# Another order of each engine's work in a step: rows turned first in the sum by source, z's sums ahead of q times k in the attention

### What is the reference?

```python
# layer 2: attention over the edges; 4 heads of 16; _L1_gnn_ref
q, k, v = feats @ Wq + bq, feats @ Wk + bk, feats @ Wv + bv
score = exp(clip(sum(k[src] * q[dst], axis=-1) / sqrt(64), -5.0, 5.0))
wv = segment_sum(v[src] * score[..., None], dst)
z = segment_sum(score, dst)
wv = wv / (z[..., None] + 1.0)
h = feats @ Wf + bf + wv @ Wo + bo
h = h + layernorm(h) * gamma + beta
x = layernorm(x + h)
# layer 3: sum by source; _L2_gnn_ref
out = segment_sum(x[dst], src)          # msgs = x[edge_index[1]], summed by edge_index[0]
x = layernorm(x + out)
```

### What does the change do?

In `spread`, TensorE's step is reordered: the chunk's rows are turned right behind the first transpose of x, and the turning back of the sums and the first centring move ahead of the second half's products. ScalarE copies the first half of x ahead of the root and places the sums ahead of the next tile's part of x. In `attention`, VectorE sums z's squares first, then multiplies q with k, and only then spreads the own rows and finishes a chunk. There the float row number is kept instead of a 0/1 flag; the compare moves into the instruction that used the flag, and the cast to integers is done once at the end.

```diff
@@ attention
-        lone = sb("src_lone", [P, CHUNKS * CT])
+        row = sb("src_row_float", [P, CHUNKS * CT])
...
-                dve.tensor_scalar(lone[:, i * CT:(i + 1) * CT], pB[:, CT * WZ:CT * WZ + CT], float(ROWS), None, ALU.is_ge)
-                dve.tensor_copy(g["src_row"][:, i * CT:(i + 1) * CT], pB[:, CT * WZ:CT * WZ + CT])
+                dve.tensor_copy(row[:, i * CT:(i + 1) * CT], pB[:, CT * WZ:CT * WZ + CT])
...
-                out_links(dve.tensor_tensor(st[:, 3, 3 * CT:4 * CT], st[:, 3, 3 * CT:4 * CT], lone[:, i * CT:(i + 1) * CT], ALU.mult))
+                out_links(dve.scalar_tensor_tensor(st[:, 3, 3 * CT:4 * CT], row[:, i * CT:(i + 1) * CT], float(ROWS), st[:, 3, 3 * CT:4 * CT], ALU.is_ge, ALU.mult))
...
                     sum_runs(n + 1)
+                if chunk(n - 1):
+                    sum_z_squares(n - 1)
+                if chunk(n + 2):
+                    multiply(n + 2)
                 if chunk(n + 3):
                     spread_own(n + 3)
                 if chunk(n - 2):
                     finish(n - 2)
-                if chunk(n + 2):
-                    multiply(n + 2)
-                if chunk(n - 1):
-                    sum_z_squares(n - 1)
+            dve.tensor_copy(g["src_row"][:, :], row[:, :])
@@ spread, TensorE
                 if tile(n + 1):
                     turn_d(n + 1, 0)
+                if chunk(n + 1):
+                    turn(n + 1)
                 if tile(n):
                     products_d(n, 0)
                 if tile(n + 1):
                     turn_d(n + 1, 1)
-                if chunk(n + 1):
-                    turn(n + 1)
+                if chunk(n):
+                    turn_back(n)
+                if tile(n + 1):
+                    centre_d(n + 1, 0)
                 if tile(n):
                     products_d(n, 1)
-                if chunk(n):
-                    turn_back(n)
-                for a in range(2):
-                    if tile(n + 1):
-                        centre_d(n + 1, a)
+                if tile(n + 1):
+                    centre_d(n + 1, 1)
@@ spread, ScalarE
             for n in range(-1, STEPS + 1):
+                if tile(n + 1):
+                    copy_x(n + 1, 0)
                 if n >= 0:
                     root.root(act, n + 1)
-                for a in range(2):
-                    if tile(n + 1):
-                        copy_x(n + 1, a)
+                if tile(n + 1):
+                    copy_x(n + 1, 1)
+                if chunk(n):
+                    place_sums(n)
                 if tile(n + 2):
                     part_x(n + 2)
-                if chunk(n):
-                    place_sums(n)
```

### What does the profiler show before the change?

The page is one execution under the profiler, slowest core; times in us unless marked ns, Lnnn a source line. Parts: engine busy times, 40 slices in busy tenths (PEclk is TensorE's granted clock), DMA queues, the critical chain, the costliest instruction groups (busy, mean ns, idle before and its releaser), DMA issues. The chain is left out here.

```text
span 4024.1 us, 43231 instructions
## 1 busy us (share of the span) xinstructions
PE 2585.8 (64%) x12369; PEld 1824.3 (45%) x12369; DVE 2726.1 (68%) x5827; ACT 1509.3 (38%) x2672; POOL 2541.6 (63%) x2554
## 2 busy tenths in 40 slices
PE   6888888877887589999957777762222235433332
PEld 4555555543444345555546666651222234422221
DVE  6776555578886478778836776767999978733333
ACT  4555555545555345445524444431222212100000
POOL 4445444437777646666547777747777657677777
PEclk9999899976555567667759999985555555555555
DMA  3545444432222212222223343326667647411111
GB/s 123 190 163 170 162 163 163 163 121 64 64 63 65 68 47 74 70 71 71 63 65 121 119 127 117 123 100 216 224 225 236 228 159 231 154 39 37 38 37 29
DMA packets 256065, 479.09 MB, mean 119 GB/s; under 512 B 94546, under 2 KB 142004, under 8 KB 242902
## 3 DMA queue, kind: packets, MB, share of 16 engines
q1 hardware_dynamic: 173190, 375.37, 27.3%
q0 software_dynamic: 81536, 100.77, 10.6%
q10 hardware_dynamic: 1104, 0.20, 0.0%
HBM read 274.20 MB, written 204.95 MB: 119 GB/s over the span
## 5 line engine op out<-in xcount | busy, mean ns | idle before, releaser
L2108 POOL DMA_INDIRECT h_rows<-H,src_row x392 | 377.8, 964 | 176.2 <-issue 108.8
L866 POOL DMA_INDIRECT ends<-in_norm_x,dst_edge x196 | 192.7, 983 | 351.1 <-DMA messages<-ends 305.2
L2152 PE MATMUL pT<-ident,h_scaled 128*64 128x128 f32 x392 | 104.0, 420 | 430.7 <-DVE h_scaled L2306 430.7
L1370 POOL DMA_INDIRECT XA<-x_rows,scat_down_x x196 | 195.1, 996 | 208.5 <-DVE x_rows L1649 156.0
L2166 PE MATMUL pW<-w_biased,running 65*128 65x64 f32 x1176 | 278.1, 418 | 47.9 <-DVE running L2298 45.0
L2152 PE MATMUL pT<-ident,x_src 128*64 128x128 f32 x196 | 51.9, 420 | 399.3 <-DVE x_src L2325 399.3
L1761 POOL DMA_INDIRECT XA<-sum_rows,scat_src x196 | 227.0, 1158 | 129.0 <-ACT sum_rows L1870 83.8
L2166 PEld LDWEIGHTS pW<-w_biased,running 65*128 65x128 f32 x1176 | 265.1, 330 | 84.4 <-DVE running L2298 81.8
L2306 DVE TENSOR_TENSOR h_scaled<-h_rows,pR 128x256 f32<-128x256 f32 x98 | 40.3, 411 | 356.2 <-DMA h_rows<-H,src_row 356.2
L2152 PEld LDWEIGHTS pT<-ident,h_scaled 128*64 128x64 f32 x392 | 57.4, 170 | 452.1 <-DVE h_scaled L2306 444.9
L880 POOL DMA_INDIRECT rec<-messages,edge_id x196 | 197.4, 1007 | 94.2 <-issue 56.1
(11 more groups left out here) (390 smaller groups left out, 8048.0 us busy)
## 6 DMA issues: line engine op xcount, KB each, us to landing
XA<-fill_tile SPq DMA_DIRECT2D x50, 1024.0 KB
x_and_sum<-XA SPq DMA_DIRECT2D x50, 1024.0 KB, 4.8
T<-y SPq DMA_DIRECT2D x50, 528.0 KB
x_tile<-T SPq DMA_DIRECT2D x50, 528.0 KB
x_turned<-in_x_turned SPq DMA_DIRECT2D x50, 512.0 KB
X2B<-y SPq DMA_DIRECT2D x50, 512.0 KB
x_dense<-X2B SPq DMA_DIRECT2D x50, 512.0 KB, 6.4
out<-y SPq DMA_DIRECT2D x50, 512.0 KB, 5.0
```

The lines of the kernel that those rows point to most:

```text
L866: pool.indirect_dma_start(ends[:, b, t, ND:XS], None, g["in"]["norm_x"], bass.IndirectOffsetOnAxis(g["dst_edge"][:, col], 0)).then_inc(got ...
L1370: pool.indirect_dma_start(halves(g["XA2"]), bass.IndirectOffsetOnAxis(g["scat_down_x"][:, col], 0), xr[:, b, t, :], None, bounds_check=2 * ...
L2108: pool.indirect_dma_start(hs[:, b, t, :], None, H12[k], bass.IndirectOffsetOnAxis(g["src_row"][:, col], 0)).then_inc(got_h[k][b], 16)
L2152: last = pe.transpose(pT[m % 2][0:H, t * P:(t + 1) * P], src[:, c % 2, t, :], g["ident"][:, :])
```

### What were the times without the change?

| | before |
|---|---|
| median of 3 runs | 4021.84 us (4014.72 to 4027.99) |
| profiled execution, its own time | 4026.22 us |
| span in its trace | 4024.1 us |
| PE (TensorE matmul) busy | 2585.8 us, 64% |
| DVE (VectorE) busy | 2726.1 us, 68% |
| ACT (ScalarE) busy | 1509.3 us, 38% |
| POOL (GpSimd) busy | 2541.6 us, 63% |
| granted TensorE clock, mean | 0.705 |

### Faster or slower?

New time over old: 0.977, so faster.

The changed kernel takes 3929.3 us (median of 4 runs, 3917.4 to 3932.55) against 4021.39 us before (4 runs, 4014.72 to 4027.99): a ratio of 0.977, 95% interval 0.9751 to 0.9789, or 92 us less. The profiled execution took 3926.22 us, its span is 3923.8 us.

The account below looks back on a forecast made before the run. GpSimd was to bound the sum by source at 10.65 us a step, and the loop from centred z to h's squares the attention; 4022 - 55 (sum by source) - 6 (attention) = 3961 us, range 3930 to 3992.

Parts of the forecast that it names:

- 55 us from the sum by source: Sum by source: 49 steps going from 11.78 to 10.65 us each, a gain of 55 us.
- 6 us from the attention: Attention: multiplying earlier takes away part of TensorE's 14.0 us of waiting for q times k, a gain of 6 us.
- The main cause: Sum by source: VectorE's scan loses its 1.93 us wait a step for turned rows, leaving VectorE 9.9 us.
- The step that failed there: Sum by source: once VectorE's wait goes, GpSimd binds at 10.65 us a step, counted over all 49 steps.
- The step that failed in the attention: Attention: TensorE 93% busy at clock 0.71; VectorE's later work lies beside the loop from centred z to h's squares; 6 us.
- The rival: Sum by source: TensorE's clock falls to 0.71, its 9 us a step become 12.4, kernel near 4050 us; slower given 0.05.

### Why was the prediction too small on both stages?

The forecast was 3961 us: 55 us from the sum by source, 6 us from the attention. The direction was right, and the kernel gained 92 us, 31 more, just outside the range given.

**The main cause, as forecast.** In the sum by source, VectorE's scan waited 1.93 us in each step for rows that TensorE turned only behind a transpose that waited for ScalarE's copy, which stood behind the root of the variance VectorE had just written. The change broke that loop: the wait fell from 85.1 us in 44 scans to 2.7 us in 43, and the stage from 576.6 to 507.1 us from its first to its last y. The forecast left VectorE a step of 9.9 us with the wait taken away; undisturbed steps take 9.84. What carries it is the copy's place: with ScalarE's first copy of x moved ahead of the root and all else in the stage as before, it takes 507.8 us. With TensorE's new order and the copy left behind the root it takes 519.4 us. The forecast named both moves and did not see that the first suffices, and that turning the rows first adds nothing to it (507.1 us with both).

**The step that failed there: 49 steps at GpSimd's pace of 10.65 us.** The forecast let GpSimd, which issues four gathers and four scatters of rows a step, set the pace once VectorE's wait was gone. It does become the limit: with one scatter in four left out, the steps are 9.84 us nearly to the end and the stage takes 476.5 us. But the forecast put that limit on every step. GpSimd begins with four chunks gathered ahead, 16 issues; at its real pace (451.7 us for 328 issues, 1.38 us each) this is a lead of 22 us, of which a step of 9.84 us uses 8 x 1.38 - 9.84 = 1.2 us. By this estimate the lead lasts 18 or 19 steps, and the changed kernel has 17 steps of 9.84 us from its first y to its first long step. The pace itself was mis-sized the other way: 11.0 us for eight issues, not 10.65, mainly since the gap of 0.3 us ahead of the first scatter of a chunk had been hidden in its wait for the sums. The stage adds up as 17 steps of 9.84 us (167.2 us), 29 that average 10.9 (315.5 us) and the last three, 24.4 us together: a mean step of 507.1 / 49 = 10.35 us and a gain of 69.5 us instead of 55.

**The step that failed in the attention: TensorE's clock was held constant.** The forecast held that the order of VectorE's later work lies beside the loop that sets the stage, so that only part of TensorE's 14.0 us of waiting for q times k could go, and counted 6 us. That wait did go, but other waits of TensorE grew by more: its idle time rose from 0.89 to 1.15 us a step. The stage lost 29.4 us all the same, because its matmuls took 10.68 us of a step instead of 11.55, at a granted clock of 0.76 instead of 0.70; over 48 steps that is 42 us less matmul time and 13 us more waiting. Five traces with the new order have the stage at 563.5 to 576.5 us, two with the old at 597.2 and 590.3 us. In the medians of the kernels the attention's part is smaller: the kernel with the attention's old order and the new sum by source took 3945.64 us, 16 us more than the changed one and 80 us less than the kernel before beside it (4025.83 us). Both ways of counting put each stage's gain above its forecast.

**What in the order does it** was also guessed too simply: with q times k alone moved ahead the stage took 616.4 us, longer than before the change: VectorE then stood 2.35 us a step waiting for the keys and did z's sums only behind that. With z's sums ahead of the product it took 564.9 us, with the old flag and cast in place, so the dropped instruction has no part that shows. The place of one reduction of 0.66 us, behind the product or ahead of it where VectorE would have waited, separates 616.4 from 564.9 us, in the medians 3974.59 from 3917.91 us. Again it is TensorE's matmul time that differs, 12.05 us of a step at a clock of 0.68 against 10.49 at 0.78, and not its waiting (0.79 against 1.27).

**The rival did not come.** Packed more tightly, TensorE was to lose its clock in the sum by source and bring the kernel to 4050 us. It held 1.00 in the first stretch, where it was busiest (88%), and fell to 0.95 to 0.98 only later, where it had to wait for gathered rows.

What stays open: why the half-rate stretches of the attention take up more of its time in the old order and in the one with q times k alone ahead. In the timelines TensorE's waits come ahead of the falls of the clock, but they do not account for them: before the change the clock stayed at 1.00 from 1588 to 1614 us of the attention with waits of 1.17 and 0.91 us in a step, and it averaged 0.97 to 0.98 over most of the sum by source, where TensorE waited some 1.9 us in a step for one copy. No run here held the clock while the order was changed.

### What carries over to other kernels?

Follow a wait back through the orders of all engines until it comes back to the engine that waits; here one copy that stood behind an instruction it did not need closed the loop, and moving it alone was worth 69 us. When the next limit is an engine that has worked ahead, count the steps its lead lasts before putting its pace on them, and take its pace from busy time and all its gaps, the one in front of a waiting instruction too. Before moving an instruction ahead in an engine that runs in order, look at what it would wait for there, and put ready work in front of it; in the attention here, where TensorE's granted clock moved with the order of work, the place of an instruction of 0.66 us was worth 1.07 us a step. And a shorter stage need not be one with fewer waits: compare busy time, idle time and clock of each order before naming the cause.

### What did the runs show of the hardware that was not expected?

An indirect DMA issue on GpSimd takes longer when it starts while VectorE runs an instruction with two inputs in SBUF. From the timeline of the changed kernel, sum by source and attention:

```profile
2191.50 1.22 DVE L1926 TENSOR_TENSOR y<-z_centred,stats_d 128x1024 f32<-128x1024 f32 x1
...
2191.79 1.74 POOL L1753 DMA_INDIRECT x_rows<-X2S,x_row  x1 [0.30 <-issue]
```

```profile
1741.67 1.28 DVE L1624 TENSOR_TENSOR_SCAN running<-keep_row,running,v_weighed 68x512 f32<-68x512 f32 x1
...
1742.32 1.43 POOL L1362 DMA_INDIRECT src_own_rows<-T,src_slot  x1 [0.30 <-issue]
```

In both the issue ends 0.8 us after VectorE's instruction, where issues beside them take 0.94 to 1.02 us. The Trainium skill, GPSIMD Engine Reference, section Specifications, says that GpSimd's interface to SBUF is shared with VectorE, and that instructions of VectorE with two SBUF inputs contend for it; these rows agree, 1.74 against 0.95 us. Between 2110 and 2560 us of the changed kernel, the 42 issues that start inside y, whose two inputs lie in SBUF, take 1.76 us in the median; the 43 that start inside the sum of z's squares, which is as long and has one input, take 0.94 to 1.02 us. That makes some 30 of GpSimd's 450 us in the stage that it limits.

In the attention of the changed kernel TensorE's granted clock fell from 1.00 to 0.50, the lower of its two levels, in nearly every second step, around waits of 0.61 and 1.08 us, and rose again after, most often, some 10 us of work at 0.50. The Trainium skill, TensorE: Matmul & The Clock Gate, section HAM oscillation, tells of a matmul kernel that loses the clock anew in each round of its loop, because TensorE waits there for a DMA. The alternation of steps of 9.42 and 14.4 us is like that; the cause is not shown to be the same, since the waits here are short ones for VectorE, and the kernel before kept 1.00 through waits of 1.17 and 0.91 us.
